# Delta rule's gates worked out in its own first round; local layers close their groups at other places

## The chip, the core and the metric

The kernel runs on one core of a Trainium2 chip. Its engines are TensorE (PE; PEld is its weight load), VectorE (DVE), ScalarE (ACT), GpSimd (POOL) and SyncE (SP, which issues the DMAs). Each runs its own queue in order; engines wait for each other by semaphores. The metric is device time in microseconds.

## What is computed

A network of four layers on 4 sequences of 512 tokens with 128 channels, everything in float32. After each attention part and each feed-forward part the residual sum is normalized. Three places matter here.

The second layer's feed-forward part is itself a stack of two local layers, each of this form (cut):

```python
h = shift_token(x)                       # half of the channels come from the token before
q, k, v = split(h @ wqkv)                # 8 heads of 64
q = l2norm(q) * qs;  k = l2norm(k) * ksc
q, k = rotary_xpos(q, k)
o = local_attention(q, k, v)             # windows of 64, each sees itself and the one before
x = x + o @ wo
h = shift_token(x)
h = (h - mean(h)) / sqrt(var(h) + 1e-05) * lg + lb
a, g = split(h @ w1 + b1)
x = x + (a * gelu(g)) @ w2 + b2
```

The third layer's attention is linear attention: rmsnorm of q and k, rotary, relu, sums of keys and values, a division, a projection and another rmsnorm.

The fourth layer's attention is a gated delta rule with 8 heads:

```python
beta = sigmoid(bb)                       # bb, aa = hidden @ b_w.T, hidden @ a_w.T
g = -exp(A_log) * softplus(aa + dt_bias)
alpha = exp(g)
# per token: S = S * alpha; S = S + k (v - k S) beta; o = q S
```

## The kernel before, in words

The program is a row of stages (`with core.stage()`), each a block with a queue per engine; all engines meet between two blocks, and the next block's SP first clears the semaphores of the one before. A token tile has 128 tokens; there are 16, four of them a group, which is one sequence.

**Local layers** (`windowed_layer`, run twice; the first has `kept=None`, the second adds a kept copy of x). The work on a tile is spread over five windows, and window w runs stage 0 of tile w beside stage 1 of tile w-1 and so on up to the output projection of tile w-4. Each engine has a function `window(w)` that lists its pieces by hand; that order sets everything. `group_at(w, s)` gives the group g for which w = 4(g+1) - 1 + s. A group is closed in the windows behind its last tile: when its attention has been added (L2542), PE shifts half of the channels by one token (`shift_half`, L2273), DVE takes statistics (`statistics`, L2547, L2550, L2554), POOL takes the root (`root_of_group`, L2143 on) and the negative mean, DVE makes the first half of the normalized operand (`first_half`, L2561), ACT the second from PSUM (`second_half`, L2434), PE turns it (`turn_operand`, L2284), ACT scales it into `xn_chan` (`scale_operand`, L2440), and POOL adds the bias of the coming sum (`add_bias`, L2161, with `kept` also L2164). Groups 0 to 2 are closed in this way inside the windows, group 3 behind them. In the windows POOL turns and scales the keys (sine L2111, cosine L2104, root of the norms L2137, sum L2117, scale L2124), DVE does the same for the queries and takes the maxima (L2521), copies the turned probabilities (L2537) and floors the norms (L2516).

PE waits in `project_out` (L2266) of the first tile of a group for `second_ready` of the group before, since the shifted half lies in the same PSUM bank.

**Linear attention** (`linear_attention`) runs a loop over sequences: POOL takes the roots for q and k, then for the output (L1611, L1613), then for the join behind the layer (L457, L459); DVE normalizes a finished sequence (L479) three steps late and ends each (`finish`, L1804 on).

**Delta rule.** `delta_gates` is a stage by itself: 16 score matmuls on PE (L2691), a chain of 18 small steps on DVE with an exponential on ACT in it, the decay on ACT (L2704), a transpose, two rows stored in DRAM (L2683, L2684). Then `delta_rule` starts: SP loads the rows back, broadcast over the partitions (L2883), DVE scans them (`decays`, L3215), POOL takes the diagonal off (`strict`, L3159), and `first_x` (L3225) begins the first inversion. Its rounds are (head, sequence) pairs; `window(new, mid, old)` lists each engine's pieces for three rounds at once. The taps of the convolution are L3205, the projections of K, Q and V L2920.

## Time and profile before

| | |
|---|---|
| runs, median of 3 | 2569.21 us (2567.13 to 2569.64) |
| the profiled execution | 2565.14 us |
| its span | 2563.4 us |
| mean granted TensorE clock | 0.949 of full |
| first local layer, second local layer | 976 to 1254 us, 1254 to 1536 us |
| linear attention | 1536 to 1613 us |
| token mixing | 1613 to 1647 us |
| delta gates, then the delta rule | from 1647 us, from 1667.5 us |

Times in the rows are microseconds from the start of the span. A granted clock of 1.00 is 2.4 GHz and 0.50 is 1.2 GHz; a mean between the two is a mixture in time. "Busy" is the time in which an engine executes; what it waits for stands in brackets behind a row.

### The profile page before, as it was taken

How to read it: one execution, taken by the hardware profiler on the slowest of the kernel's cores; microseconds unless marked ns; L12 is line 12 of the kernel's file. 1: busy time of each engine (PE TensorE's matmuls, PEld its weight loads, DVE VectorE, ACT ScalarE, POOL GpSimd, SP SyncE). 2: the span in 40 equal slices, each digit the busy share in tenths (PEclk: the TensorE clock that was granted, in tenths of full speed). 3: DMA queues.
4: the chain of work that ended last, by engine and by line, in shares of the span. 5: the costliest groups of instructions: out<-in, count | busy, mean ns of one | idle time of the engine just before them, and what ended most of it. 6: DMA issues, size and time to landing. Idle time of an engine off the chain costs nothing. (4 is left out here: it accounts for less than half of the span.)

```text
span 2563.4 us, 43253 instructions
## 1 busy us (share of the span) xinstructions
PE 2341.9 (91%) x14681; PEld 1587.6 (62%) x14681; DVE 1678.4 (65%) x3763; ACT 1362.0 (53%) x3610; POOL 604.8 (24%) x558
## 2 busy tenths in 40 slices
PE   7998997999999997888898886589999999999877
PEld 4555564444444444555465554368888888888754
DVE  3666545666666677776587757466777776777634
ACT  5775222777777775776487644234444444444322
POOL 0000001000000006663366612122323233332300
PEclk9999998999999998999899997689999999999979
DMA  4100000000000000000000000001001001101000
GB/s 137 46 1 1 13 18 7 5 5 4 4 4 4 4 0 1 1 1 1 1 2 1 1 1 1 1 35 38 23 19 39 22 19 39 38 2 39 1 1 16
DMA packets 22763, 38.27 MB, mean 15 GB/s; under 512 B 5632, under 2 KB 15904, under 8 KB 20544
## 3 DMA queue, kind: packets, MB, share of 16 engines
q1 hardware_dynamic: 22592, 36.06, 4.4%
q8 instruction: 99, 1.62, 0.3%
q14 instruction: 72, 0.59, 0.1%
HBM read 34.87 MB, written 1.18 MB: 14 GB/s over the span
## 5 line engine op out<-in xcount | busy, mean ns | idle before, releaser
L810 DVE TENSOR_REDUCE full_neg_max<-psum 128x2 f32<-128x1024 f32 x128 | 156.7, 1224 | 96.8 <-PE psum L653 96.8
L2977 PE MATMUL psum<-delta_inverse,delta_defect 128*128 128x128 f32 x1280 | 177.4, 282 | 3.7 <-ACT delta_defect L3104 3.4
L760 ACT ACTIVATE full_probs<-psum,full_neg_max 128x512 f32<-128x512 f32 x256 | 174.4, 691 | 2.1 <-DVE full_neg_max L810 2.1
L2966 PE MATMUL psum<-delta_system,delta_inverse 128*128 128x128 f32 x1280 | 172.8, 278 | 0.9 <-DVE delta_inverse L3247 0.9
L664 PEld LDWEIGHTS psum<-identity,full_probs 128*128 128x128 f32 x1024 | 112.1, 140 | 96.3 <-issue 92.3
L2966 PEld LDWEIGHTS psum<-delta_system,delta_inverse 128*128 128x128 f32 x1280 | 156.4, 192 | 22.2 <-DVE delta_inverse L3247 19.3
L2977 PEld LDWEIGHTS psum<-delta_inverse,delta_defect 128*128 128x128 f32 x1280 | 155.2, 191 | 16.7 <-ACT delta_defect L3104 16.7
L3247 DVE SCALAR_TENSOR_TENSOR delta_inverse<-delta_inverse,psum 128x512 f32<-128x512 f32 x160 | 109.6, 685 | 69.7 <-PE psum L2977 69.4
L653 PE MATMUL psum<-full_k_chan,full_q_chan 64*128 64x512 f32 x512 | 145.9, 647 | 1.1 <-ACT full_v_tok L727 0.7
L3205 DVE SCALAR_TENSOR_TENSOR delta_kq<-psum,rule_w_conv,delta_kq 128x511 f32<-128x511 f32 (+2 forms) x192 | 139.6, 741 | 0.2
L664 PE MATMUL psum<-identity,full_probs 128*128 128x128 f32 x1024 | 138.0, 278 | 1.3 <-ACT full_probs_t L753 1.3
L675 PE MATMUL psum<-full_probs_t,full_v_tok 128*64 128x512 f32 x512 | 137.6, 617 | 1.2 <-DVE full_heads_out_t L796 1.2
L2198 PE MATMUL psum<-window_w_qkv,xn_chan 128*128 128x512 f32 x192 | 120.6, 713 | 18.1 <-ACT local_v_tok L2395 7.4
L748 ACT ACTIVATE full_probs<-full_probs,full_inverse 128x512 f32<-128x512 f32 x128 | 92.6, 723 | 74.4 <-DVE full_inverse L783 74.4
L3104 ACT COPY delta_defect<-psum 128x512 f32<-128x512 f32 x160 | 93.6, 585 | 72.3 <-PE psum L2966 72.3
L457 POOL TENSOR_SCALAR full_join_rstd<-full_join_moments 128x4 f32<-128x4 f32 x4 | 0.9, 227 | 524.6 <-DVE full_join_moments L451 524.6
L818 DVE COPY full_probs_t<-psum 128x512 f32<-128x512 f32 x128 | 88.4, 691 | 55.4 <-PE psum L664 55.3
L2416 ACT ACTIVATE local_probs<-psum,local_neg_max 128x192 f32<-128x192 f32 (+1 forms) x256 | 102.6, 411 | 18.8 <-DVE local_neg_max L2521 18.2
L2920 PE MATMUL psum<-xn_chan,rule_w_in 128*128 128x512 f32 x192 | 101.1, 610 | 11.1 <-POOL delta_corner L3152 6.3
L2537 DVE COPY local_probs_t<-psum 128x512 f32<-128x512 f32 (+1 forms) x128 | 78.6, 614 | 48.4 <-PE psum L2239 47.0
L3111 ACT ACTIVATE delta_u<-psum,beta 128x128 f32<-128x128 f32 x128 | 47.1, 368 | 118.1 <-PE psum L2994 118.1
L2137 POOL TENSOR_TENSOR local_norm<-local_norm,local_power 128x16 f32<-128x16 f32 x32 | 93.9, 2935 | 53.1 <-DVE local_norm L2516 52.5
(411 smaller groups left out, 5788.5 us busy)
## 6 DMA issues: line engine op xcount, KB each, us to landing
delta_decay<-decay_rows SPq DMA_DIRECT2D x8, 1024.0 KB, 5.7
delta_product<-decay_rows SPq DMA_DIRECT2D x8, 1024.0 KB, 4.7
eight_w<-in_w_experts SPq DMA_DIRECT2D x8, 384.0 KB, 3.1
all_pairs_w_land<-in_w_attn SPq DMA_DIRECT2D x8, 256.0 KB, 2.7
rule_w_in<-in_w_in SPq DMA_DIRECT2D x8, 256.0 KB, 2.5
window_w_qkv<-in_w_qkv_local SPq DMA_DIRECT2D x2, 768.0 KB, 4.4
x_tok<-in_tokens SPq DMA_DIRECT2D x4, 256.0 KB, 4.2
past_weights<-in_w_attn SPq DMA_DIRECT2D x4, 256.0 KB, 4.5
```

The source lines that it names most:

```text
L653: tick = nc.tensor.matmul(banks[:, h, :], q_chan[rows, seq % 2, bass.ts(i, P)], k_chan[rows, seq % 2, :])
L664: tick = nc.tensor.transpose(pt_banks[:, h, bass.ts(j, P)], probs[:, s % P_RING, h, bass.ts(j, P)], core.identity[:])
L675: tick = nc.tensor.matmul(pv_bank[h * E:(h + 1) * E, :], v_tok[:, seq % 4, j, h * E:(h + 1) * E], probs_t[:, seq % 2, h, j, :], start=(j = ...
L760: nc.scalar.activation(probs[:, s % P_RING, h, :], score_banks[s % 2][:, h, :], ACT.Exp, bias=neg_max[:, s % STEPS, h:h + 1], accum_out=ro ...
L810: nc.vector.tensor_reduce(neg_max[:, s % STEPS, :], score_banks[s % 2], AX_X, ALU.max, negate=True).then_inc(max_ready, 1)
L2198: nc.tensor.matmul(free_bank[:], core.xn_chan[:, bass.ts(tile, P)], w_qkv[:, which, :]).then_inc(raw_ready[which], 1)
L2416: tick = nc.scalar.activation(probs[:, s % P_RING, h, W + first:2 * P], both[:, h, first:KEYS], ACT.Exp, bias=neg_max[:, t, head:head + 1] ...
L2920: tick = nc.tensor.matmul(bank[:], w_in[:, which, :], core.xn_chan[:, bass.ts(b, N)])
L2966: tick = nc.tensor.matmul(defect_bank[:, bass.ts(t, P)], x[:, t, :], w[:, t, :])
L2977: tick = nc.tensor.matmul(r_bank[:, bass.ts(t, P)], defect[:, t, :], x[:, t, :])
L3205: nc.vector.scalar_tensor_tensor(out[:, back:N], in_bank[which][:, 0:N - back], w_conv[:, which, TAPS - 1 - back:TAPS - back], out[:, back:N],
L3247: tick = nc.vector.scalar_tensor_tensor(x, x, 2.0, by_tile(r_bank), ALU.mult, ALU.subtract)
```

## The change

Three places are edited.

1. **Local layers.** POOL's `root_of_group` moves from the end of window 4g+6 into window 4g+7, behind the sine and cosine of the key tile, and no longer makes the negative mean. DVE's `statistics` moves ahead of the copy of the fourth pair of probabilities. ACT's `second_half` is gone; DVE makes both halves (`both_halves`) at the end of window 4g+7, second half first. ACT's `scale_operand` moves ahead of the copies of the turned queries and keys. POOL's `add_bias` moves behind the cosine, and with `kept` the bias goes onto the kept copy in windows 1 to 4.
2. **Linear attention.** POOL takes the join's root ahead of the output's root; DVE normalizes the third sequence in step 4, behind the last `take_out`, and not in step 5.
3. **Delta rule.** The stage `delta_gates` is gone. A class `Gates` holds the same steps; `delta_rule` calls them in its first round: the scores on PE behind the projections of K and Q, the chain on DVE behind the taps of K and Q, then the taps of V, then `decays`. The store of the rows stands ahead of SP's loads.

The core of the diff:

```diff
@@ linear_attention, POOL and DVE
+                    if inside(at - 2):
+                        join_up.root(pool, at - 2)
                     if inside(at - 1):
                         out_root(at - 1)
-                    if inside(at - 2):
-                        join_up.root(pool, at - 2)
...
-                    if inside(at - 3):
+                    if inside(at - 3) and at < B + 1:
                         join_up.normalize(dve, at - 3)
...
+                    if at == B:
+                        join_up.normalize(dve, at - 2)
@@ windowed_layer, POOL
                     nc.gpsimd.tensor_tensor(r, r, power[:, 0:T], ALU.pow).then_inc(rstd_ready, 1)
-                    nc.gpsimd.tensor_scalar(minus, moments[:, group(g), 0], -1.0, None, ALU.mult
-                                            ).then_inc(minus_ready, 1)
-                    pool.wait_ge(rstd_ready, g + 1)
-                    pool.wait_ge(minus_ready, 2 * g + 1)
-                    nc.gpsimd.tensor_tensor(minus, minus, r, ALU.mult).then_inc(minus_ready, 1)
...
                 def window(w):
-                    for g in group_at(w, 5): add_bias(g)
                     for tile in at(w, 0):
                         turn_sin(pool, nc.gpsimd, tile, 1, 1)
                         turn_sin(pool, nc.gpsimd, tile, 1, 0)
                         turn_cos(pool, nc.gpsimd, tile, 1)
+                    for g in group_at(w, 4): root_of_group(g)
+                    for g in group_at(w, 5): add_bias(g)
+                    if kept is not None and 1 <= w <= B:
+                        add_bias_to_kept(w - 1)
+                    for tile in at(w, 0):
                         root(tile)
                         turn_sum(pool, nc.gpsimd, tile, 1)
                         scale(pool, nc.gpsimd, tile, 1)
-                    for g in group_at(w, 3): root_of_group(g)
@@ windowed_layer, ACT
                     for tile in at(w, 1): square(tile, 1)
+                    for g in group_at(w, 6): scale_operand(g)
                     for tile in at(w, 2): copy_chan(tile, 0)
...
-                    for g in group_at(w, 5): second_half(g)
-                    for g in group_at(w, 6): scale_operand(g)
@@ windowed_layer, DVE
-                def first_half(g):
+                def both_halves(g):
+
                     dve.wait_ge(moments_ready, g + 1)
                     dve.wait_ge(rstd_ready, g + 1)
+                    for t in range(GROUP):
+                        i = g * GROUP + t
+                        tick = nc.vector.tensor_scalar(operand[:, i, D // 2:D], shift_bank[:, t * (D // 2):(t + 1) * (D // 2)],
+                                                       moments[:, i, 0:1], rstd[:, i:i + 1], ALU.subtract, ALU.mult)
+                    tick.then_inc(second_ready, 1)
...
-                    for g in group_at(w, 5): first_half(g)
+                    for g in group_at(w, 4): statistics(g)
                     for tile in at(w, 3): copy_pt(tile, 3)
                     for tile in at(w, 0): norm_sums(tile)
-                    for g in group_at(w, 4): statistics(g)
...
                     for tile in at(w, 0): turn_sum(dve, nc.vector, tile, 0)
+                    for g in group_at(w, 4): both_halves(g)
@@ delta_rule: SP, PE, ACT, DVE
                 core.clear_spent(sp)
+                gates.store(sp)
...
                     if new: project(new, Q)
+                    if new == FIRST: gates.scores(pe)
...
                     if new: project(new, Z)
+                    if new == FIRST: gates.turn(pe)
...
                     if new: first_tap(new, Q)
...
+                    if new == FIRST: gates.exponent(act)
                     if new: first_tap(new, V)
+                    if new == FIRST: gates.decay(act)
...
+                gates.exponent_of_rates(act)
                 act.wait_ge(constants_ready, 2)
...
-                    if new: decays(new)
+                    if new and new != FIRST: decays(new)
...
                     if new: tap(new, Q, 3)
+                    if new == FIRST:
+                        gates.chain(dve)
+                        for back in range(1, TAPS): tap(new, V, back)
+                        decays(new)
                     if new: first_x(new)
...
+                gates.rates(dve)
                 dve.wait_ge(constants_ready, 2)
```

How the queues move is best seen in their rows (line, operation, what it writes and reads, shape, and how many in a row).

POOL in the first local layer, where group 0 is closed; `local0_part` is the key being turned, `local0_norm` the norms. Before:

```order
L2117 TENSOR_TENSOR local0_part2<-local0_part2,local0_part3 128x512
L2124 TENSOR_TENSOR local0_k_rotated<-local0_part2,local0_norm 128x512
L2143 TENSOR_SCALAR local0_rstd<-local0_moments 128x4
L2145 TENSOR_TENSOR local0_rstd<-local0_rstd,local0_power 128x4
L2146 TENSOR_SCALAR local0_minus_mean<-local0_moments 128x4
L2150 TENSOR_TENSOR local0_minus_mean<-local0_minus_mean,local0_rstd 128x4
L2111 TENSOR_TENSOR local0_part3<-local0_k_raw,window0_table3 128x8x32 x2
L2104 TENSOR_TENSOR local0_part2<-local0_k_raw,window0_table2 128x512
L2137 TENSOR_TENSOR local0_norm<-local0_norm,local0_power 128x16
L2117 TENSOR_TENSOR local0_part2<-local0_part2,local0_part3 128x512
L2124 TENSOR_TENSOR local0_k_rotated<-local0_part2,local0_norm 128x512
L2161 TENSOR_TENSOR x_tok<-x_tok,gated0_row 128x512
```

And now:

```order
L2113 TENSOR_TENSOR local0_part3<-local0_k_raw,window0_table3 128x8x32 x2
L2106 TENSOR_TENSOR local0_part2<-local0_k_raw,window0_table2 128x512
L2145 TENSOR_SCALAR local0_rstd<-local0_moments 128x4
L2147 TENSOR_TENSOR local0_rstd<-local0_rstd,local0_power 128x4
L2139 TENSOR_TENSOR local0_norm<-local0_norm,local0_power 128x16
L2119 TENSOR_TENSOR local0_part2<-local0_part2,local0_part3 128x512
L2126 TENSOR_TENSOR local0_k_rotated<-local0_part2,local0_norm 128x512
L2113 TENSOR_TENSOR local0_part3<-local0_k_raw,window0_table3 128x8x32 x2
L2106 TENSOR_TENSOR local0_part2<-local0_k_raw,window0_table2 128x512
L2165 TENSOR_TENSOR x_tok<-x_tok,gated0_row 128x512
L2139 TENSOR_TENSOR local0_norm<-local0_norm,local0_power 128x16
L2119 TENSOR_TENSOR local0_part2<-local0_part2,local0_part3 128x512
```

The root of the group stood ahead of the sine and cosine of a key tile (L2111, L2104) and stands behind them (now L2113, L2106), ahead of the same tile's norms; the two rows on `minus_mean` are gone, and the bias (L2161, now L2165) follows the next tile's cosine.

DVE at the same closing, from the cosine of the query tile on. Before:

```order
L2537 COPY local0_probs_t<-psum 128x2x128
L2510 TENSOR_REDUCE local0_norm<-local0_squares 128x16
L2547 BN_STATS local0_parts<-x_tok 128x6 x4
L2550 BN_STATS local0_parts<-psum 128x6 x4
L2554 BN_AGGR local0_moments<-local0_parts 128x2 x4
L2521 TENSOR_REDUCE local0_neg_max<-psum 128x2
L2537 COPY local0_probs_t<-psum 128x512
```

And now:

```order
L2106 TENSOR_TENSOR local0_part0<-local0_q_raw,window0_table0 128x512
L2542 BN_STATS local0_parts<-x_tok 128x6 x4
L2545 BN_STATS local0_parts<-psum 128x6 x4
L2549 BN_AGGR local0_moments<-local0_parts 128x2 x4
L2532 COPY local0_probs_t<-psum 128x2x128
L2505 TENSOR_REDUCE local0_norm<-local0_squares 128x16
L2516 TENSOR_REDUCE local0_neg_max<-psum 128x2
```

The statistics (BN rows) changed places with the copy of the turned probabilities and the sum of the squares.

DVE where it makes the operand (`branch`). Before, in the window behind:

```order
L2521 TENSOR_REDUCE local0_neg_max<-psum 128x2
L2104 TENSOR_TENSOR local0_part0<-local0_q_raw,window0_table0 128x512
L2561 TENSOR_SCALAR branch<-x_tok,local0_moments,local0_rstd 128x64 x4
L2537 COPY local0_probs_t<-psum 128x512
L2510 TENSOR_REDUCE local0_norm<-local0_squares 128x16
```

And now, at the end of the window of the statistics:

```order
L2532 COPY local0_probs_t<-psum 128x512
L2119 TENSOR_TENSOR local0_part0<-local0_part0,local0_part1 128x512
L2558 TENSOR_SCALAR branch<-psum,local0_moments,local0_rstd 128x64 x4
L2562 TENSOR_SCALAR branch<-x_tok,local0_moments,local0_rstd 128x64 x4
L2516 TENSOR_REDUCE local0_neg_max<-psum 128x2
L2522 RECIPROCAL local0_inverse<-local0_row_sum 128x2
L2113 TENSOR_TENSOR local0_part1<-local0_q_raw,window0_table1 128x8x32
```

Eight pieces stand between the sum of the turned query and the next window's first maximum, where four stood in the middle of that window.

PE from the scores of the gates to the first inversion (`rule_w_in` are the projections, `delta_kq` the Gram and score products). Before:

```order
L2691 MATMUL psum<-gates_w_ab,xn_chan 128x16 x16
L2694 MATMUL psum<-identity,delta_gates_gate 128x128
L67 UNCONDITIONAL_BRANCH
L2900 UNCONDITIONAL_BRANCH
L2920 MATMUL psum<-xn_chan,rule_w_in 128x512 x3
L2940 MATMUL psum<-delta_kq 128x128 x4
L2917 MATMUL psum<-rule_w_in,xn_chan 128x128 x4
L2953 MATMUL psum<-identity,delta_x_first 128x128 x4
```

And now:

```order
L2931 MATMUL psum<-xn_chan,rule_w_in 128x512 x2
L2688 MATMUL psum<-gates_w_ab,xn_chan 128x16 x16
L2931 MATMUL psum<-xn_chan,rule_w_in 128x512
L2951 MATMUL psum<-delta_kq 128x128 x4
L2928 MATMUL psum<-rule_w_in,xn_chan 128x128 x4
L2694 MATMUL psum<-identity,delta_gates_gate 128x128
L2964 MATMUL psum<-identity,delta_x_first 128x128 x4
L2958 MATMUL psum<-delta_kq 128x128 x4
L2977 MATMUL psum<-delta_system,delta_inverse 128x128 x4
```

The scores stand between the projections of Q and V, and no meeting of the engines (L67) lies behind them.

## Rows read from the trace of the kernel before

**Rows 1.** The page: busy us, share, instructions of each engine:

```profile
PE 2341.9 (91%) x14681; PEld 1587.6 (62%) x14681; DVE 1678.4 (65%) x3763; ACT 1362.0 (53%) x3610; POOL 604.8 (24%) x558
```

**Rows 2.** Stretches of layer 0: engines' busy time, clock, DMA share, GB/s:

```profile
1018.04:1030.42 12.38, 12.38 (x95) 8.06 (x94) 11.26 (x22) 9.88 (x32) 8.52 (x7) 1.00 0.00 1
...
1054.14:1068.75 14.61, 12.07 (x79) 7.48 (x78) 11.95 (x35) 10.86 (x35) 7.39 (x10) 1.00 0.00 1
1068.75:1088.32 19.57, 14.88 (x99) 10.10 (x98) 11.86 (x24) 10.94 (x34) 12.23 (x9) 0.83 0.00 0
...
1170.00:1183.26 13.26, 11.10 (x77) 7.02 (x76) 11.44 (x34) 9.50 (x30) 6.04 (x9) 1.00 0.01 2
1183.26:1201.35 18.09, 13.18 (x93) 9.48 (x93) 8.09 (x19) 8.73 (x31) 8.45 (x6) 0.81 0.00 0
```

**Rows 3.** The same view of layer 1, its third closing:

```profile
1463.03:1479.68 16.65, 11.73 (x93) 8.32 (x93) 8.10 (x19) 8.35 (x30) 9.71 (x7) 0.90 0.01 2
```

**Rows 4.** Timeline, POOL in the first closing: start, us, instruction, [idle before <-releaser]:

```profile
1063.89 0.23 POOL L2143 TENSOR_SCALAR local_rstd<-local_moments 128x4 f32<-128x4 f32 x1 [6.83 <-DVE local_moments L2554]
...
1069.05 2.92 POOL L2137 TENSOR_TENSOR local_norm<-local_norm,local_power 128x16 f32<-128x16 f32 x1
```

**Rows 5.** Timeline, DVE in the same closing:

```profile
1060.76 0.42 DVE L2537 COPY local_probs_t<-psum 128x256 f32<-128x256 f32 x1 [1.15 <-PE psum L2239]
...
1062.22 0.59 DVE L2547 BATCH_NORM_STATS2 local_parts<-x_tok 128x6 f32<-128x64 f32 x4
...
1063.72 0.50 DVE L2521 TENSOR_REDUCE local_neg_max<-psum 128x2 f32<-128x384 f32 x1
...
1067.19 0.55 DVE L2521 TENSOR_REDUCE local_neg_max<-psum 128x2 f32<-128x384 f32 x1
...
1076.78 0.97 DVE L2561 TENSOR_SCALAR branch<-x_tok,local_moments,local_rstd 128x64 f32<-128x64 f32 x4
```

**Rows 6.** Timeline, PE before the operand's transposes, first and third closing:

```profile
1077.86 1.09 PE L2284 MATMUL psum<-identity,branch 128*128 128x128 f32 x4 [4.70 <-issue]
...
1191.93 1.09 PE L2284 MATMUL psum<-identity,branch 128*128 128x128 f32 x4 [4.84 <-issue]
```

**Rows 7.** One source line, L2111 on DVE: ns min/median/max:

```profile
L2111 DVE TENSOR_TENSOR local_part<-local_q_raw,window_table x64: 409/426/1491, 979.2 to 1453.2; 128x256 f32<-128x256 f32 x64
```

**Rows 8.** Timeline, end of linear attention:

```profile
1599.24 0.38 DVE L451 BATCH_NORM_AGGREGATE linear_join_moments<-linear_join_parts 128x2 f32<-128x6 f32 x4
...
1601.93 1.01 POOL L1613 TENSOR_TENSOR linear_out_rms<-linear_out_rms,linear_power 128x4 f32<-128x4 f32 x1
...
1605.39 1.13 DVE L1804 SCALAR_TENSOR_TENSOR linear_projected<-linear_projected,linear_out_rms,lin_g_out 128x128 f32<-128x128 f32 x4
```

**Rows 9.** Timeline, delta gates and the delta rule's first round:

```profile
1647.00 6.98 PE L2691 MATMUL psum<-gates_w_ab,xn_chan 128*128 128x16 f32 x32 [0.93 <-PEq L67]
...
1654.02 0.29 DVE L2725 TENSOR_TENSOR delta_gates_gate<-psum,gates_dt_bias 128x128 f32<-128x128 f32 x1 [6.36 <-PE psum L2691]
...
1660.77 0.31 ACT L2704 ACTIVATE delta_gates_gate<-delta_gates_gate 128x128 f32<-128x128 f32 x1 [5.53 <-DVE delta_gates_gate L2744]
...
1663.10 0.29 DVE L2751 COPY delta_gates_decay_row<-psum 128x128 f32<-128x128 f32 x1
...
1664.07 0.78 SPq L2683 DMA_DIRECT2D decay_rows<-delta_gates_decay_row  x1
...
1667.90 3.78 PE L2920 MATMUL psum<-xn_chan,rule_w_in 128*128 128x512 f32 x4 [6.30 <-POOL delta_corner L3152]
...
1668.12 0.35 SPq L2883 DMA_DIRECT2D delta_decay<-decay_rows  x1
...
1672.95 1.22 DVE L3215 TENSOR_TENSOR_SCAN delta_d_t<-delta_decay,rule_identities 128x512 f32<-128x512 f32 x1 [8.91 <-DMA delta_decay<-decay_rows]
...
1674.35 1.27 POOL L3159 TENSOR_TENSOR delta_d_strict<-delta_d_t,rule_identities 128x512 f32<-128x512 f32 x1 [6.35 <-DVE delta_d_t L3215]
...
1679.98 1.13 DVE L3225 SCALAR_TENSOR_TENSOR delta_x_first<-psum,neg_beta,delta_d_strict 128x128 f32<-128x128 f32 x4 [1.37 <-PE psum L2940]
```

235 lines of the change are left out of this document (117 added, 118 removed).

## Prediction

> **What bounds the kernel now.** I read the page's busy shares first: TensorE (PE) works 91% of the span and no other engine is near it [rows 1], so a change pays only where PE stands still or runs slowly. Then I cut the first local layer at its output projections (L2266, one per token tile), because each interval between two of them is one window of the software pipeline [rows 2]. In the ordinary window from 1018.04 PE is busy for all of its 12.38 us at full clock: PE is the bound there. The two windows that close a group are different: 14.61 us with PE busy 12.07, and 19.57 us with PE busy 14.88 and a mean granted clock of 0.83. That is 34.18 us where PE has some 25 us of work. Each layer has three such closings inside the windows. The first two of either layer read within half a us of this pair; the third is 13.26 + 18.09 in layer 0 and 13.26 + 16.65 in layer 1 [rows 2, 3].
>
> The timeline tells where the time goes. POOL runs the group's root one window ahead of the statistics: it stands 6.83 us at L2143, until DVE has the moments, and only then turns the key tile that has been waiting. Its own root of the norms (L2137, 2.92 us) comes at 1069.05 [rows 4]; DVE needs it, reaches the four pieces L2561 only at 1076.78 [rows 5], and PE stands 4.70 us before the transposes of the operand (L2284), 4.84 us in the third closing [rows 6]. Those four transposes took 1.09 us; 1.09 is the 1.2 GHz level, twice what the same four take at 2.4. So a closing costs three things: waits in the first window (14.61 - 12.07 = 2.5), the stand of 4.7 to 4.8, and about 2 us of slow work behind it (14.88 - 12.38 - 0.55).
>
> **The locals: POOL's root moved behind the key's sine and cosine.** The statistics now come on DVE ahead of the copy L2537 at which DVE idled 1.15 us waiting for PE [rows 5]; from L2547 to the next reduction they take 1.50 us, so about 1.2 of it falls into that hole and the rest pushes the copy by 0.3. POOL gets moments at about 1061, while it is idle anyway before L2137, and its two operations on 128x4 (0.2 and 1.0) are over before DVE delivers the floor of the norms. POOL's wait of 6.83 and what hangs on it should be gone. The additions of the bias (128x512, 1.27 us each, as POOL's L3159 of that size [rows 9]) go into the same hole of POOL; two operations on minus_mean go altogether; the kept sum goes to windows 1 to 4, into the same hole. I cost these at nothing: the cover is the stretch in which POOL waits for L2516, and without it each would delay L2137 by its 1.3.
>
> **What the move puts in its place.** DVE takes over ACT's four pieces from PSUM and both halves now stand at the window's end. The trace has no such piece from PSUM; the nearest is L2561 from SBUF, four in 0.97 [rows 5]. I take 1.0 for the four, ends 0.8 and 1.4 (half of it more, for a slower source). Following DVE: the reduction that stood at 1063.72 moves to about 1062.5, since the statistics have gone from ahead of it; from there to the next window's first reduction the queue is 3.47 us (1063.72 to 1067.19) [rows 5], which gives 1066.1 with a short wait; the second halves end at 1067.1, the first at 1068.1. PE is at its output projection at 1054.14 + 12.07 = 1066.2 and waits 0.9 for the second halves. DVE is then 2.0 late against its usual place and PE only 0.9, and PE meets DVE again at the transposes of the operand, which need DVE's add of the next tile: I put another 0.8 there. Together 1.7 a closing. Ends: 0, if DVE's slack (12.38 - 11.26 = 1.1 a window [rows 2]) takes up the lag; 4, if DVE's operations also wait for POOL and ACT's scaling of the turned operand, now ahead of its copies, holds PE.
>
> Queued behind DVE's new wait for rstd are the next tile's maximum and, through it, ACT's exponents; behind ACT nothing waits any more for a group.
>
> **Sum of the locals.** First closings: 12.07 + 12.38 + 0.55 + 1.7 = 26.7 against 34.18, 7.5 saved, four times: 30.0. Third closings: 11.10 for the first window; 18.09 - 4.84 - 2.0 of slow work = 11.25 for the second; with 1.7 that is 24.0 against 31.35 and 29.91: 7.3 and 5.9 [rows 2, 3, 6]. In all 43.2. The last group's closing, behind the windows, frees ACT of four pieces, but PE has its down-projection there; nothing, and nothing if DVE takes them.
>
> A row shows one more thing. DVE's L2111 takes 409 ns at best and 1491 at worst for the same 128x256 [rows 7]. By the Trainium skill, "SBUF — State Buffer", section "Who interferes with whom", a DVE operation with two SBUF inputs or in a two-port mode and a GpSimd operation exclude each other on a shared pair of ports for a whole instruction. The trace agrees (409 to 1491 ns). By that rule the first halves of the operand, tensor_scalar from SBUF, could wait behind POOL's addition at the window's end, which speaks against this place for them; what that would cost is the first rival.
>
> **Linear attention.** POOL takes the join's root ahead of the output's root, and DVE normalizes the third sequence before it waits for the last output root. Now the last finish (L1804) starts at 1605.39, behind a root and a normalization; POOL had its operand at 1601.93 + 1.01 = 1602.94 [rows 8]. The moments of the third sequence are complete at 1599.6, so its root (1.3) and normalization (1.1) fit before 1602.9. Finish starts at 1603.0: 2.4 saved, all of it on the path, because the rest of the stage hangs on it. Ends 1.5 and 2.6.
>
> **The delta gates.** The removed stage spans 1647.0 to about 1667.5. Its chain stays; what is saved is only what now lies beside it. PE does the K and Q projections first: 0.4 (POOL's memsets) + 3.78, then the sixteen score matmuls (6.98): the chain starts at 1658.2, not 1654.02. To ACT's decay 6.75 -> 1664.95; 0.31 + the transpose, then DVE's copy at 1665.9 (now 1663.10, since DVE stood behind the sigmoid's table load); 0.97 later the store is issued, 1666.9 against 1664.07. From store to load 4.05, of which I take off 0.5 for the barrier and the semaphores cleared: 1670.4. Load to scan 4.83: 1675.2. Scan to the end of POOL's L3159: 1674.35 + 1.27 - 1672.95 = 2.67; first_x at 1678.0 against 1679.98 [rows 9]. So 2.0 earlier, although all the taps and 3.8 us of projections lie beside the chain. The store's two DMAs and SP's wait for them stand ahead of all SP's loads; nothing but the load of head 0 hangs on them. PE now has nothing between its last projection and first_x, some 12 us, and I expect the 1.2 GHz level behind it, as behind the stands in the locals; I price the slow work that follows like that behind the stands in the locals: 2 lost, ends 1 and 3. If the scores run at 2.4 GHz because the projections precede them, 3.3 more is gained. Between 2.0 - 2 with slow scores and 5.3 - 2 with fast ones I take +0.9, nearer the slow end, since the scores of today run slow for all of their 6.98 us; ends -1.5 and +5.
>
> **Sum.** 43.2 + 2.4 + 0.9 = 46.5. The profiled execution took 2565.14: 2518.6. The median of the runs is 2569.21, 4.1 above it: 2522.7. A measurement of this kernel can tell about 0.2%, 5 us, from no change.
>
> **Rivals.** (1) POOL and DVE exclude each other at the window's end. Each closing then loses up to 1.3 for the first halves behind POOL's addition and as much again in the lag that PE sees: 4 instead of 1.7, six times 2.3 = 14 us less: 2537. For it: 409 against 1491 ns. Against it: the second halves, for which PE waits, come first, and the POOL addition that blocks DVE's sine today would have passed by then. (2) Everything is hidden: stalls of 0 and fast scores: 10 + 4 more, 2508. (3) POOL still blocks: moments come too late for its new place, DVE's floor being the earlier; then only part of a closing goes, say 2 us each plus 3: 2554. Against it: the statistics stand before the norm's sum on DVE. (4) Slower: the shifted phase makes DVE the bound of every window. Price: each operation that POOL blocks costs up to 1491 - 409 = 1.08 us; three more a window put DVE at 11.26 + 3.2 = 14.5 against PE's 12.38, 2.1 us in each of some 26 windows, 55 us: 2578. It decides from the point at which DVE's busy time in a plain window passes 12.4, one blocked operation more than now. Against it: the plain windows' own order is unchanged, and PE, which sets their phase, stays the busiest.
>
> **How the numbers follow.** The forecast 0.73; (1) 0.13; (2) 0.07; (3) 0.04; (4) 0.03. The range takes in the forecast with the ends of its terms and (1) and (2): 2508 to 2541. Faster by over 0.2%: 0.95; within: 0.02; slower: 0.03.
>
> **What would show it.** In the profile after: POOL's wait at the group's root under 2 us (now 6.83); pairs of closing windows of 26 to 28 us with the clock at 1.00; a PE wait of about 1 us before the output projection, put down to DVE's operand; no wait of 4.7 before the operand's transposes; the last finish of linear attention 2.4 after less wait; first_x 30 to 32 us after the stage of the delta layer begins (now 33.0), with PE's clock at 0.50 behind it. Wrong it would be if plain windows grow beyond 12.4, or if the pair stays above 30.

## The result, and the profile after

| | median | range | runs |
|---|---|---|---|
| before | 2569.43 us | 2567.13 to 2571.18 | 4 |
| changed | 2528.89 us | 2525.31 to 2531.18 | 4 |

The ratio is 0.9841 (95% interval 0.9824 to 0.9859): 40.5 us faster, where 46.5 were forecast, and 6 us above the forecast time of 2523, inside its range. The profiled execution of the changed kernel took 2528.96 us (span 2527.2) against 2565.14, so the two traces differ by only 36.2, because the profiled execution of before lay under its own median. The steps are followed in the traces, so their sum is 36.2.

The page again, the row that answers to [rows 1]:

```profile
PE 2333.7 (92%) x14681; PEld 1576.4 (62%) x14681; DVE 1693.7 (67%) x3795; ACT 1354.6 (54%) x3578; POOL 600.7 (24%) x542
```

Layer 0, one window of the pipeline per row, cut at the output projections (now L2271), with the columns of [rows 2]: an ordinary window, the first closing, the third closing. Behind the dots at the end is the third closing of layer 1, as in [rows 3].

```profile
1020.34:1032.73 12.39, 12.39 (x95) 8.06 (x94) 11.27 (x22) 9.91 (x32) 8.51 (x7) 1.00 0.01 2
...
1056.45:1070.03 13.58, 12.16 (x80) 7.32 (x78) 12.91 (x38) 10.74 (x33) 10.22 (x10) 1.00 0.01 2
1070.03:1083.99 13.96, 13.21 (x99) 8.54 (x100) 12.32 (x26) 9.90 (x31) 9.52 (x8) 1.00 0.01 1
...
1158.95:1172.53 13.58, 11.10 (x77) 7.02 (x76) 12.91 (x38) 10.16 (x32) 10.22 (x10) 1.00 0.01 2
1172.53:1184.15 11.62, 11.62 (x93) 8.24 (x93) 9.71 (x19) 7.03 (x24) 3.43 (x3) 0.85 0.00 0
...
1420.23:1433.81 13.58, 11.11 (x77) 7.02 (x76) 12.91 (x38) 10.17 (x32) 10.23 (x10) 1.00 0.01 2
1433.81:1445.33 11.52, 10.16 (x92) 7.28 (x92) 9.70 (x19) 7.02 (x24) 3.43 (x3) 1.00 0.00 0
```

A closing pair (the two windows that close a group) takes 13.58 + 13.96 = 27.54 us where it took 34.18. The ordinary window is as it was (12.39 us, PE busy in all of it), and the granted clock is 1.00 in the pair. The third closing is 13.58 + 11.62 = 25.2 in layer 0 and 13.58 + 11.52 = 25.1 in layer 1. From first to last output projection the two layers took 199.65 + 197.88 = 397.5 us before and take 180.15 + 179.91 = 360.1: 37.5 saved, of which 26.5 at the four pairs and 11.0 at the two third closings.

POOL and then DVE in the first closing (timeline: start, length, instruction, idle before it and its releaser), against [rows 4] and [rows 5]:

```profile
1063.87 0.23 POOL L2145 TENSOR_SCALAR local_rstd<-local_moments 128x4 f32<-128x4 f32 x1 [0.45 <-DVE local_moments L2549]
...
1067.01 2.90 POOL L2139 TENSOR_TENSOR local_norm<-local_norm,local_power 128x16 f32<-128x16 f32 x1 [1.81 <-DVE local_norm L2511]
1069.88 1.28 POOL L2119 TENSOR_TENSOR local_part<-local_part 128x512 f32<-128x512 f32 x1
1071.23 1.04 POOL L2126 TENSOR_TENSOR local_k_rotated<-local_part,local_norm 128x512 f32<-128x512 f32 x1
```

```profile
1063.70 0.37 DVE L2532 COPY local_probs_t<-psum 128x256 f32<-128x256 f32 x1
...
1068.79 1.09 DVE L2558 TENSOR_SCALAR branch<-psum,local_moments,local_rstd 128x64 f32<-128x64 f32 x4
1069.80 2.97 DVE L2562 TENSOR_SCALAR branch<-x_tok,local_moments,local_rstd 128x64 f32<-128x64 f32 x4
1072.69 0.54 DVE L2516 TENSOR_REDUCE local_neg_max<-psum 128x2 f32<-128x384 f32 x1
```

POOL waits 0.45 us for the moments, not 6.83, and its root of the norms starts 1.8 behind the end of the group's root (1063.87 to 1065.2), held up by DVE and no longer by the moments. DVE does the second halves from PSUM in 1.09 us and then the first halves in 2.97. Those four took 0.97 before; they now stand beside POOL's L2119 and L2126. The next maximum, which ACT's exponents wait for, starts only at 1072.69.

PE's waits in the first closing, and the one at the third (against [rows 6]):

```profile
1064.21 0.63 PE L2244 MATMUL psum<-identity,local_probs 128*128 128x128 f32 x4 [0.37 <-DVE local_probs_t L2532]
...
1070.03 1.13 PE L2271 MATMUL psum<-window_w_out,local_heads_out_t 128*128 128x128 f32 x8 [0.74 <-DVE branch L2558]
...
1074.82 0.66 PE L2289 MATMUL psum<-identity,branch 128*128 128x128 f32 x4 [0.30 <-DVE x_tok L2537]
...
1077.68 0.63 PE L2215 MATMUL psum<-identity,local_k_rotated 128*128 128x128 f32 x4 [0.45 <-ACT local_q_chan L2412]
```

```profile
1172.53 1.58 PE L2271 MATMUL psum<-window_w_out,local_heads_out_t 128*128 128x128 f32 x8 [1.80 <-DVE branch L2558]
```

The 4.70 before the transposes of the operand (now L2289) are gone; 0.30 is left there. In their place PE waits 0.37 for a copy that the statistics push, 0.74 for the second halves, and 0.45 for a copy of ACT behind the scaling. In the third closing, where PE has one projection less to do, it waits 1.80 for the second halves, and the window is 13.58 all the same: here DVE sets it.

The end of linear attention on DVE, and PE in the delta layer's first round, with the stretches from the stage's begin to the first operand (first_x, now L3241) and from there to the next one ([rows 8, 9]):

```profile
1568.72 1.14 DVE L1804 SCALAR_TENSOR_TENSOR linear_projected<-linear_projected,linear_out_rms,lin_g_out 128x128 f32<-128x128 f32 x4 [0.68 <-POOL linear_out_rms L1613]
```

```profile
1615.04 6.84 PE L2688 MATMUL psum<-gates_w_ab,xn_chan 128*128 128x16 f32 x32
...
1642.21 1.11 PE L2964 MATMUL psum<-identity,delta_x_first 128*128 128x128 f32 x4 [12.85 <-DVE delta_x_first L3241]
```

```profile
1611.09:1641.03 29.94, 16.04 (x55) 12.46 (x55) 15.22 (x36) 5.70 (x9) 1.68 (x4) 0.56 0.20 75
1641.03:1663.97 22.94, 19.49 (x108) 16.02 (x109) 10.51 (x18) 8.50 (x15) 3.77 (x3) 0.78 0.00 0
```

The last scaling stands 66.32 us behind the first projection of linear attention (1502.40), before 68.82 (1605.39 - 1536.57): 2.5 earlier. The first operand comes 29.9 us after the delta stage's begin, before 32.9: 3.0 earlier. But the round behind it takes 22.94 us at a clock of 0.78, where before it took 19.86 at 1.00, and nothing of the 3.0 is left: the two rounds take 52.9 us together, before 52.8.

### The profile page after: what moved, and what is told of

The parts are those of the page before. It is cut to its first block and busy times, and to the rows that moved or that the text cites. A ratio compares the mean times of both kernels' runs of the same rounds, so it can differ in the third digit from the quotient of the medians.

```text
span 2527.2 us, 43220 instructions
## 1 busy us (share of the span) xinstructions
PE 2333.7 (92%) x14681; PEld 1576.4 (62%) x14681; DVE 1693.7 (67%) x3795; ACT 1354.6 (54%) x3578; POOL 600.7 (24%) x542
## 5 line engine op out<-in xcount | busy, mean ns | idle before, releaser
L3175 POOL TENSOR_TENSOR delta_d_strict<-delta_d_t,rule_identities 128x512 f32<-128x512 f32 x32 | 40.7, 1273 | 295.0 <-DVE delta_d_t L3231 295.0
L3124 ACT ACTIVATE delta_u<-psum,delta_gates_beta 128x128 f32<-128x128 f32 x128 | 47.2, 369 | 117.9 <-PE psum L3005 117.9
L2139 POOL TENSOR_TENSOR local_norm<-local_norm,local_power 128x16 f32<-128x16 f32 x32 | 93.8, 2933 | 55.4 <-DVE local_norm L2511 55.0
L1302 ACT ACTIVATE experts_gated<-psum 128x512 f32<-128x512 f32 x64 | 38.2, 597 | 122.9 <-PE psum L1264 118.4
```

Of the source, the lines that this page charges most:

```text
L2139: nc.gpsimd.tensor_tensor(norm[:, tile % RING, :, :], norm[:, tile % RING, :, :], power[:].unsqueeze(1).broadcast_to([P, 2, H]), ALU.pow). ...
```

## The experiments

Every run is told as a ratio to the kernel before, timed beside it, and by its "local windows": the sum of the two stretches from first to last output projection, from its own trace (before 397.5, changed 360.1).

| | edit | ratio (95%) | local windows |
|---|---|---|---|
| changed | | 0.9841 (0.9824 to 0.9859) | 360.1 |
| x1 | before + locals | 0.9876 (0.9861 to 0.9891) | 360.2 |
| x2 | before + linear | 0.9996 (0.9987 to 1.0005) | 399.5 |
| x3 | before + gates | 0.9994 (0.9984 to 1.0003) | 397.6 |
| x4 | changed, POOL's root back | 0.9845 (0.9830 to 0.9861) | 364.7 |
| x5 | changed, first halves back | 0.9914 (0.9895 to 0.9932) | 382.2 |
| x6 | before + first halves moved | 0.9922 (0.9905 to 0.9938) | 375.2 |
| x7 | changed, first halves past POOL | 0.9806 (0.9790 to 0.9822) | 354.6 |
| x8 | changed, second halves sooner | 0.9829 (0.9813 to 0.9845) | 359.5 |
| x9 | x7 and x8 | 0.9813 (0.9797 to 0.9829) | 352.7 |
| x10 | x9 and x11 | 0.9805 (0.9790 to 0.9820) | 352.7 |
| x11 | changed, scores first | 0.9835 (0.9821 to 0.9848) | 360.2 |
| x12 | changed, extra matmuls | 0.9839 (0.9826 to 0.9853) | 360.2 |

The column also shows its own scatter: x2 and x3 have the local layers of the kernel before and read 399.5 and 397.6 against 397.5, while x1, x11 and x12, with those of the changed kernel, lie within 0.1 of it.

### The three parts, each alone (x1, x2, x3)

Each is the kernel before with the part of the diff that names it: the locals (POOL's, ACT's and DVE's windows of windowed_layer), linear attention (the two orders), the gates (class Gates and what calls it).

> The kernel before with the part on the local layers alone. Theory (the parts add up, and the locals carry nearly all): the windows of the two layers give back 6.65 us at each of the four first closings, 6.15 and 4.8 at the third ones, 37.5 in all, as in the profile after; the time 34 to 38 us below the kernel before, pairs of closing windows at 27.5, the clock 1.00 in them. Rival (the later stages matter too: the 40.5 us of the medians hold more than 3 us from the linear attention or the delta gates): only 30 to 33 us below the kernel before.

> The kernel before with the part on linear attention alone (POOL's two roots in the other order, the third normalization ahead of the last output's scaling). Theory: the last scaling of the stage 2.5 us earlier in the trace, 1.7 to 2.5 us of the time. Rival (the root that comes late is hidden by the projection behind it): 0 in the time although the row moves.

> The kernel before with the part on the delta gates alone. Theory: the first operand of the delta rule stands 3.0 us earlier, counted from the stage's begin, and the next round's gives all of it back (3.1), since PE works at the 1.2 GHz level for longer; the time within 0.5 us of the kernel before. Rival (the clock would have fallen anyway, the merged round saves): 2 to 3 us below. Rival (the longer stand costs more than it saves): 1 to 3 us above.

In the traces the parts nearly add up. The local windows of x1 are those of the changed kernel to 0.1 us. In x2 the last scaling waits 0.68 us for POOL as in the changed kernel, and from the first projection of linear attention to the delta stage it takes 108.6 us against 110.5 before (108.8 in the changed kernel). x3 has its first operand at 30.1 and the next 21.7 us later, 51.8 together against 52.8: the next round gives back 1.9 of the 2.9 won, where its theory had all of it, and where the changed kernel's trace gives back all of its 3.0. The times are less clear. x1 is 32 us under the kernel before (median 2535.37 against 2567.69), which is what its rival said, though its local windows are the theory's; its four runs lie between 2524.25 and 2536.82, and the lowest is the one profiled. In that one the first output projection of layer 0 comes at 1012.1, in the thirteen other traces at 1018.0 to 1021.7, though no edit touches anything ahead of it. x2 and x3 are 1.0 and 1.3 us under the kernel before, with intervals that hold no change at all; the whole 2.5 us at x2 is still inside its interval (2567.69 x 0.0013 is 3.3), so neither theory nor rival of x2 and x3 is decided by time.

### What in the locals does it (x4, x5, x6)

x4 puts POOL's root back to the end of the window ahead:

```diff
-                    for g in group_at(w, 4): root_of_group(g)
...
+                    for g in group_at(w, 3): root_of_group(g)
```

> The changed kernel with one thing undone: POOL's root of a group stands at the end of its window again, one window ahead of the statistics. Theory (the block of POOL is the cause): POOL waits 5 to 7 us for the moments again, the root of the norms comes late, DVE's both halves and PE behind it; pairs of closing windows at 32 to 35 us and most of the 37 us lost, the time 2555 to 2568. Rival (the halves on ACT and DVE in the next window were the cause, POOL's place is incidental): pairs at 27 to 29, the time within 8 us of the changed kernel.

```profile
1063.36 0.23 POOL L2145 TENSOR_SCALAR local_rstd<-local_moments 128x4 f32<-128x4 f32 x1 [4.12 <-DVE local_moments L2549]
...
1067.42 2.90 POOL L2139 TENSOR_TENSOR local_norm<-local_norm,local_power 128x16 f32<-128x16 f32 x1
```

```profile
1056.32:1070.28 13.96, 12.15 (x79) 7.32 (x78) 13.29 (x38) 10.51 (x33) 9.56 (x9) 1.00 0.01 2
1070.28:1084.74 14.46, 14.46 (x98) 9.72 (x99) 12.70 (x26) 10.00 (x31) 9.12 (x8) 0.88 0.00 0
```

My theory fell here. POOL waits 4.12 us for the moments again, turns the key behind them, and starts the root of the norms 11.1 us behind the output projection instead of 10.6: that is all that comes of it. (Before, it was 14.9; the moments come earlier now, since the statistics stand ahead of the norm's sum.) The pairs are 27.9 to 28.4, the local windows 4.6 us longer than in the changed kernel, the time not to be told from it. So the place of POOL's root is worth 4.6 of 37.5 us, with the statistics where they are now. What it cost with the late statistics of before is somewhere in the 15 us that x6, below, leaves over.

x5 splits both_halves and puts the first halves back to their old place; x6 does the one move alone in the kernel before:

```diff
 x5, on the changed kernel (DVE)
                     for tile in at(w, 0): turn_cos(dve, nc.vector, tile, 0)
+                    for g in group_at(w, 5): first_halves(g)
...
-                    for g in group_at(w, 4): both_halves(g)
+                    for g in group_at(w, 4): second_halves(g)

 x6, on the kernel before (DVE)
-                    for g in group_at(w, 5): first_half(g)
...
                     for tile in at(w, 0): turn_sum(dve, nc.vector, tile, 0)
+                    for g in group_at(w, 4): first_half(g)
```

> The changed kernel with the first halves of the operand alone back at their place of before: on DVE in the next window, behind the product with the cosine, so behind DVE's wait for POOL's root of the norms. Theory A (new, after the run with POOL's root back: the place of the halves on DVE is what counts, since there they no longer stand behind the scaling of the query, which waits for POOL): DVE reaches them 7 us later than now, PE stands 3 to 5 us before the operand's transposes with the clock down behind it, pairs of closing windows at 31 to 34, the time 2548 to 2565. Theory B (the one of the forecast: POOL's early root and the late root of the norms were the cause): pairs within 1.5 us of the changed kernel's 27.5, the time 2526 to 2535.

> The kernel before with one edit: the first halves of the operand stand at the end of the closing window on DVE, everything else as before (POOL's root a window ahead, the second halves on ACT, the statistics behind the norm's sum). Theory A (the place of the halves counts): the 4.7 us stand of PE before the operand's transposes goes, pairs of closing windows at 27.5 to 30, 25 to 38 us saved. Theory B (POOL's block is the cause): DVE still waits for POOL's root of the norms, pairs above 32, less than 12 us saved.

x5, DVE and PE in the second window of the first closing, and that window:

```profile
1072.34 1.53 DVE L2126 TENSOR_TENSOR local_q_rotated<-local_part,local_norm 128x512 f32<-128x512 f32 x1
...
1077.05 1.92 DVE L2564 TENSOR_SCALAR branch<-x_tok,local_moments,local_rstd 128x64 f32<-128x64 f32 x4
```

```profile
1079.07 1.08 PE L2289 MATMUL psum<-identity,branch 128*128 128x128 f32 x4 [3.57 <-issue]
```

```profile
1071.02:1090.38 19.36, 15.79 (x99) 10.69 (x100) 13.31 (x26) 10.30 (x31) 9.57 (x8) 0.82 0.00 1
```

Here DVE's scaling of the query (L2126) waits for nobody, since the norms are there in time, and the first halves still come only at 1077.05, behind ten operations of the next window; PE stands 3.57 us, the clock falls, and the window takes 19.36 us, as it did before (19.57). So the stand was not made by POOL's late root alone, as I had it: it is made by the halves' place in DVE's queue, behind the next window's work. Theory A holds, with pairs at 31.6 to 32.9 and 22 us of the local windows gone.

x6, the same stretch with everything else as before; the last two rows are POOL's root of the norms and the fourth of the first halves, which stands inside it:

```profile
1065.04 0.23 POOL L2143 TENSOR_SCALAR local_rstd<-local_moments 128x4 f32<-128x4 f32 x1 [6.83 <-DVE local_moments L2554]
...
1070.20 2.91 POOL L2137 TENSOR_TENSOR local_norm<-local_norm,local_power 128x16 f32<-128x16 f32 x1
...
1070.43 0.30 DVE L2561 TENSOR_SCALAR branch<-x_tok,local_moments,local_rstd 128x64 f32<-128x64 f32 x1
```

```profile
1068.94 1.12 PE L2198 MATMUL psum<-window_w_qkv,xn_chan 128*128 128x512 f32 x2 [1.51 <-ACT local_v_tok L2395]
...
1076.34 0.66 PE L2284 MATMUL psum<-identity,branch 128*128 128x128 f32 x4 [2.03 <-DVE x_tok L2542]
```

```profile
1069.90:1084.82 14.92, 12.89 (x99) 8.50 (x98) 12.68 (x25) 11.03 (x34) 12.73 (x9) 1.00 0.00 1
```

POOL's block (6.83), ACT's second halves (PE's wait of 1.51 behind them) and the late root, 14.9 us behind the output projection, are all still there, DVE's add waits behind the scaling of the query and PE for the add (2.03), and yet the window is 14.92 instead of 19.57. This one line gives 22.3 of the 37.5 us of the local windows, and 0.9922 of the time. It fell a little short of theory A's 25 us, with pairs at 29.5 to 31.1, and is far from theory B's 12 at most. x5 takes the move away and x6 makes it alone, and both give its share as 22 us. The rest, 15, is what the earlier statistics, POOL's order and the second halves on DVE bring together; of those only POOL's order was taken apart (x4).

### The exclusion of POOL and DVE, and a better place (x7, x8, x9)

x7 puts the first halves where POOL has finished with the key, x8 the second halves one operation sooner, x9 both:

```diff
 x7, on the changed kernel (DVE)
                     for tile in at(w, 1): scale(dve, nc.vector, tile, 0)
+                    for g in group_at(w, 5): first_halves(g)
...
-                    for g in group_at(w, 4): both_halves(g)
+                    for g in group_at(w, 4): second_halves(g)

 x8, on the changed kernel (DVE)
+                    for g in group_at(w, 4): second_halves(g)
                     for tile in at(w, 0): turn_sum(dve, nc.vector, tile, 0)
-                    for g in group_at(w, 4): both_halves(g)
+                    for g in group_at(w, 4): first_halves(g)
```

> The changed kernel with the first halves in the next window, right behind the scaling of the query and ahead of the second sine. There POOL has finished its additions of the key, with which the four halves collide now (2.97 us against 0.97 before). Theory (the exclusion is only passed on: the sine and the scaling of the query take its place beside POOL and grow from 0.40 and 0.68 to about 1.2 and 1.5): DVE gains 0.4 us or less, the pair stays at 27.2 to 27.8, the time within 3 us of the changed kernel. Rival (the exclusion costs the whole 2 us on DVE's path to PE): pairs at 26 to 26.5, 6 to 9 us gained.

> The changed kernel with the second halves of the operand one operation earlier on DVE, ahead of the query's sum of 0.68 us, the first halves staying at the window's end. Theory: PE waits for them before its output projection, 0.74 us in the pairs and 1.80 in the third closings; 0.6 us comes back at each of the six, 3 to 4 us in all, pairs at 26.9. Rival (the delay passes on to the sine and the add of the next window, and PE meets it at the operand's transposes): under 1 us in all.

> The changed kernel with the two last edits together: first halves behind the scaling of the query in the next window, second halves ahead of the query's sum at the closing window's end. Theory: the two gains are at different waits of PE (0.74 to 1.80 us at the output projection, about 1 us at the operand's transposes), so they add up; pairs at 12.97 + 12.90 = 25.9 to 26.1, the time 12 to 15 us under the changed kernel, 0.977 to 0.9785 of the kernel before. Rival (DVE is the bound of the pair by now and only one of them pays): within 1.5 us of the better one, 0.9806.

x7, DVE at the start of the second closing window, and that window:

```profile
1070.97 0.55 DVE L2516 TENSOR_REDUCE local_neg_max<-psum 128x2 f32<-128x384 f32 x1
...
1071.50 1.09 DVE L2113 TENSOR_TENSOR local_part<-local_q_raw,window_table 128x256 f32<-128x256 f32 x1
1072.52 1.53 DVE L2126 TENSOR_TENSOR local_q_rotated<-local_part,local_norm 128x512 f32<-128x512 f32 x1
1073.97 0.97 DVE L2564 TENSOR_SCALAR branch<-x_tok,local_moments,local_rstd 128x64 f32<-128x64 f32 x4
```

```profile
1071.20:1084.10 12.90, 12.90 (x99) 8.56 (x99) 11.88 (x26) 10.01 (x31) 9.01 (x7) 1.00 0.00 1
```

The halves are back at 0.97 us, and DVE's sine and scaling of the query, which took 0.40 and 0.68 in this window of the changed kernel, now stand beside POOL and take 1.09 and 1.53: of 2.0 us won at one operation 1.5 are paid at two others. DVE's busy time in the window falls by 0.44 (12.32 to 11.88), just as the theory had it. But the window falls by 1.06, to 12.90, in which PE is busy throughout, and that is the rival's number. Both were half right: the exclusion is passed on, and it matters whom it hits. The maximum now starts at 1070.97, before the blocked operations rather than behind them, and with it ACT's exponents. (The edit also takes the halves' own 0.97 from ahead of the maximum, so not all of the 1.06 need be the exclusion's.) The time is 0.9806, against 0.9841 some 9 us less. Only the 5.5 in the local windows are shown to be the edit's; in its one trace the first two rounds of the delta rule hold 4.5 more, which the edit did not touch and which the next section takes up.

x8 gave nothing of the 3 to 4 us: its pairs are 12.97 + 14.4 to 14.6, so what it wins at the output projection it loses in the next window, as its rival said. Its time can't be told from the changed kernel's. x9, the same on top of x7:

```profile
1054.83:1067.80 12.97, 12.15 (x79) 7.31 (x78) 12.30 (x37) 10.24 (x33) 9.61 (x9) 1.00 0.00 1
1067.80:1081.22 13.42, 12.97 (x98) 8.58 (x99) 12.35 (x27) 10.61 (x32) 10.08 (x8) 1.00 0.01 2
```

0.6 won in the first window, 0.5 lost in the second, 26.4 together against 26.5 of x7; beyond that only the third closing of layer 1 is shorter (23.7 against 25.2), and the time is no better. The sum that I expected failed, and the rival holds: PE's wait of 0.74 for the second halves is gone, but it now waits 0.45 for DVE's add ahead of the operand's transposes, where x7 had no wait. PE is busy for 25.1 of the 26.4 us.

### The round of the delta gates (x10, x11, x12)

```diff
 x11, on the changed kernel, the windows of PE, ACT and DVE
+                    if new == FIRST: gates.scores(pe)
                     if old: to_state(old, 0)
...
-                    if new == FIRST: gates.scores(pe)
...
+                    if new == FIRST: gates.turn(pe)
                     if new: project(new, V)
...
+                    if new == FIRST: gates.exponent(act)
                     if old: scale_by_beta(old, 1)
...
+                    if new == FIRST: gates.decay(act)
                     if new: first_tap(new, V)
...
+                    if new == FIRST: gates.chain(dve)
                     if old: right_side(old, 2)
...
-                        gates.chain(dve)

 x12, on the changed kernel (PE)
                     if new == FIRST: gates.turn(pe)
+                    if new == FIRST: keep_busy(12)
```

keep_busy issues matmuls of 128x512 from the weights of K into a bank that nobody reads then. x10 is x9 with the edit of x11.

> The last kernel with the gates' sixteen score matmuls ahead of the projections of K and Q as well, and the chain of the gates on DVE ahead of their taps. Theory: 1 to 3 us under the last kernel. Rival (nothing, as the merged round was nothing): within 0.5 us of it.

> The changed kernel with the gates' score matmuls ahead of the projections of K and Q, and the chain on DVE ahead of their taps, which then lie in DVE's wait for the decays. Theory (the chain is the path, 3.8 us of projections stand ahead of it): the store 2.5 to 4 us earlier, the first operand of the delta rule at 27 to 28 us after the stage's begin instead of 29.9, the round behind it as cold as now; 1.5 to 2.5 us gained. Rival (the longer the stand, the longer the slow work behind it): the next round's 22.9 us grows by what the first one gains, 0 in all.

> The changed kernel with 12 matmuls of 128x512, whose results nobody reads, in PE's 12.85 us stand before the transposes of the delta rule's first operand (one more piece of work, nothing taken away). Theory (the 3.1 us that the round behind loses are the clock's): the granted clock is up when the stand ends, the next round takes 19.9 to 20.5 us instead of 22.9, 2.5 to 3 us gained. Rival (the round is longer for another reason, such as the projection of Z or V that moved into it): it stays at 22.5 to 23, nothing gained, or lost where the extra matmuls end late.

PE in x12, and its two rounds:

```profile
1615.27 4.00 PE L2688 MATMUL psum<-gates_w_ab,xn_chan 128*128 128x16 f32 x32
...
1626.69 11.95 PE L2936 MATMUL psum<-xn_chan,rule_w_in 128*128 128x512 f32 x24
1639.72 0.66 PE L2968 MATMUL psum<-identity,delta_x_first 128*128 128x128 f32 x4 [1.08 <-DVE delta_x_first L3246]
```

```profile
1611.30:1638.54 27.24, 24.08 (x79) 13.99 (x79) 15.21 (x36) 5.73 (x9) 1.71 (x4) 0.79 0.22 82
1638.54:1658.40 19.86, 16.17 (x109) 12.64 (x109) 10.50 (x17) 8.38 (x15) 3.77 (x3) 1.00 0.00 1
```

With the stand filled the next round takes 19.86 us at a clock of 1.00, to the hundredth what it took before the change. So the 3.08 us that this round loses in the changed kernel are the clock's: the same work at 1.00 does not lose them, and the rival fell. The two rounds take 47.1 us against 52.9.

Not all of that is the filling. The scores took 4.00 us here, 6.84 in the changed kernel, though the two programs are the same up to there. (Each matmul counts twice in these rows: the 24 at L2936 are the 12 of the edit.) x7 shows the same without any edit in this round:

```profile
1610.52 3.99 PE L2692 MATMUL psum<-gates_w_ab,xn_chan 128*128 128x16 f32 x32
```

```profile
1606.55:1633.49 26.94, 12.44 (x55) 8.92 (x55) 15.21 (x37) 5.73 (x9) 1.71 (x4) 0.63 0.21 83
1633.49:1654.96 21.47, 17.68 (x108) 14.39 (x109) 10.50 (x17) 8.38 (x15) 3.76 (x3) 0.88 0.00 0
```

So the scores ran at the 2.4 GHz level in x5, x7, x8, x9 and x12 and at 1.2 in the changed kernel, x3 and x4, after the same 3.8 us of projections. With the stand unfilled the two rounds take 51.8 to 52.9 us with the scores at 1.2 GHz and 48.4 with them at 2.4, though no edit touches this stretch. Against the four kernels with scores at 2.4 GHz and an unfilled stand, whose next round is 21.4 to 21.5, the filling itself gave 1.6 us of the 3.08, and 1.3 in the two rounds. The Trainium skill, "TensorE: Matmul & The Clock Gate", Part 1, says that the number of matmuls at the lower clock at a kernel's start varies from run to run with the phase of the clock gate. These traces agree, far behind a kernel's start (6.84 against 4.00 us for the same 16).

x11, scores first, has them at 1.2 GHz (7.01) and its first operand at 26.8, its two rounds together 48.6: 4.3 under the changed kernel's trace and the same as the kernels where chance favoured the scores. Its rival fell: the next round was 21.7, not longer. x10 is alike, 7.01 and 48.0. Both reach with scores at 1.2 GHz what the other order reached only with scores at 2.4; two traces are too few to say that this order is free of the chance.

By time neither x11 (0.9835) nor x12 (0.9839) can be told from the changed kernel (0.9841), nor x10 (0.9805) from x7 or x9; that some microseconds are gained there is seen in single traces only.

The best versions are x7 and x10, 0.9806 and 0.9805: 2519.38 and 2518.47 us, some 10 under the changed kernel.

## Why the prediction was right, and where it was wrong

- **The bound, and that the closings are what can be saved**: right. PE's ordinary windows did not change, and the closings save 37.5 us where the traces differ by 36.2 (all else sums to a small loss).
- **"POOL's wait of 6.83 and what hangs on it"**: the step that failed. The wait went as forecast (0.45), but x4 brings 4.12 of it back for 4.6 us in all. The 4.7 us stand was put down to POOL's late root of the norms; x5 has it (3.57) with the root in time, and x6 brings more than half of the gain with the root still late. What the runs showed in its place: the first halves stood in DVE's queue behind the next window's sines, scaling, add, copy, maximum and cosine, and moving them ahead of these is 22 of the 37.5 us. The prediction priced that very move only as a cost. That the sum came out near is in this part luck: the change makes both moves, so the stand goes whichever of the two made it.
- **The pairs, 26.7 forecast, 27.5 measured**: mis-sized by 0.8. The forecast put 1.7 us of stalls; there are 2.2. The 0.9 at the output projection was 0.74, and the 0.8 in the second window was 0.75 (0.30 and 0.45). Missing were the 0.31 at L2278, which stood in the trace of before as well (0.30, at L2273), and 0.37 at the transposes behind the copy that the statistics push: the prediction had the push of 0.3 on DVE and did not carry it to PE. The remaining 0.4 is PE's own work, 12.16 + 13.21 = 25.4 us instead of 25.0; in part because the operand's four transposes take 0.66 at the 2.4 GHz level, not the half of 1.09 that the prediction took.
- **The third closings, 24.0 forecast, 25.2 and 25.1 measured**: the term "11.10 for the first window" was wrong. With less work on PE the window does not shrink: it is 13.58 in all three, with PE waiting 1.80 for DVE.
- **Pieces from PSUM**: 1.0 forecast for four, 1.09 measured.
- **Rival 1, the exclusion**: its mechanism is there (2.97 against 0.97), which I gave 0.13; its price was not, since what blocks the halves no longer blocks the sine and the scaling. By x7 the pair lost at most 1.06 to it, not 2.3.
- **Linear attention**: 2.5 at the last scaling against 2.4, but the delta stage begins only 1.7 earlier by it; the way from there took 42.43 us instead of 41.67 (42.3 in x2). x2 bears out the row; its time decides nothing.
- **The delta gates**: 3.0 won and 3.1 lost against 2.0 and 2 with 0.9 left over. The first operand came at 29.9, just outside the 30 to 32 named and 1.1 ahead of the 31.0 of the sum: the store was issued at 19.3 after the stage's begin instead of 19.9, and from store to load it took 3.2 us instead of 3.55. That cold work behind the stand eats the gain was right, at 3.1 instead of 2. The condition I named, scores at 2.4 GHz behind the projections, came true in five of the eight kernels with this order, worth 2.9 us at the scores, but not in this trace; that it came true is chance, as x12 and the changed kernel show.
- **Not forecast**: 3.4 us were lost between the closings, 2.4 of them at the head of layer 0. There the clock rose at about 1002 us instead of 997, at the same instructions. (In the traces of x7 and x11 it rose at 1007, so this too is chance.) The same 4.5 us, before and then now:

```profile
996.07:1000.57 4.50, 4.03 (x20) 1.79 (x20) 3.63 (x9) 3.14 (x12) 3.18 (x3) 0.91 0.00 0
```

```profile
996.01:1000.51 4.50, 4.50 (x19) 2.22 (x19) 2.38 (x5) 1.89 (x9) 3.18 (x3) 0.50 0.00 0
```

The sum by the traces: 37.5 (closings) - 3.4 (between them) + 1.7 (linear attention) - 0.0 (delta gates), and 0.4 from all other stages, is 36.2. Whether the medians' further 4 us are more than the executions' own scatter was not settled; x1, with the same closings, saved 32.

## What to carry to other kernels

When an engine stands at the end of a chain, look at the last link's own queue first: which operations are ahead of it there, and which of them it needs. Here, in the kernel before, POOL had the group's root done at 1065.2 and the first halves started at 1076.8. The order that made the visible wait on another engine, put back alone, cost an eighth of what was won. A forecast that names a cause should also say what happens if only that cause is removed; two runs, the one part alone and all but that part, would have told it.

Where two engines block each other, moving an operation out of the way can pass the block to the next one, as in x7; so look at what waits behind the one that it will hit, and for a place where the other engine does not block at all.

## What the runs showed of the hardware

The first and second halves of the operand are pieces of 128x64, and they took different times at the window's end. The line's spread in the changed kernel, ns of one as least, median and greatest, from PSUM and from SBUF:

```profile
L2558 DVE TENSOR_SCALAR branch<-psum,local_moments,local_rstd x32: 335/335/345, 1068.8 to 1469.1; 128x64 f32<-128x64 f32 x32
```

```profile
L2562 DVE TENSOR_SCALAR branch<-x_tok,local_moments,local_rstd x32: 302/308/1407, 1069.8 to 1470.0; 128x64 f32<-128x64 f32 x32
```

Those from PSUM never took more than 345 ns, and those from SBUF took 302 to 1407. But this is not shown to be the source's doing, since the two stand beside different operations of POOL: the second halves beside its root of the norms (L2139, the pow of 128x16), the first halves beside the sum and the scaling that follow (L2119, L2126). In x6 the fourth of the first halves lies wholly inside the root of the norms (there L2137, 2.91 us) in all six closings, and took 300 to 303 ns, though it reads SBUF. DVE's other operations agree: in the kernel before, its sum L2117 (128x512, two inputs in SBUF) took 679 to 683 ns in the 20 windows where it lay wholly inside POOL's L2137, and its scaling L2124 of the same size took 1525 to 1702 ns in the 30 windows where it lay beside POOL's other operations and 678 to 683 in the two where POOL stood idle. So what decides here is which operation POOL is running, and its root of the norms, the longest of them, holds nothing up on DVE.

The prediction cites the Trainium skill, "SBUF — State Buffer", section "Who interferes with whom", for an exclusion that lasts a whole instruction. Beside POOL's sum and scaling the traces agree (1407 and 1199 ns for a piece of some 302). Beside its root of the norms they do not (300 to 303), and there the measurement decides. The same section has DVE instructions outside the two-port modes with at most one SBUF input free of the lock; no run here shows that for the PSUM pieces, because none of them stood for long beside POOL's sum or scaling.

The filled stand showed the price of the clock most cleanly: the same round took 19.86 us behind a busy PE, and 21.4 to 23.0 behind one that had stood for 12.5 to 13.0 us. And the same 16 matmuls took 6.84 or 4.00 us at the same place in two programs that are alike up to there, so that a difference of 3 us between two traces in such a stretch is no evidence for an edit.
